# Mixing attention heads for the routed rows alone, picked by one-hot products

**Profile.** The page is one execution under the profiler, slowest core; times in us unless marked ns, Lnnn a source line. Parts: engine busy times, 40 slices in busy tenths (PEclk is TensorE's granted clock), DMA queues, the critical chain, the costliest instruction groups (busy, mean ns, idle before and its releaser), DMA issues.

```text
span 95.8 us, 2998 instructions
## 1 busy us (share of the span) xinstructions
PE 84.3 (88%) x1209; PEld 72.5 (76%) x1209; DVE 65.7 (69%) x173; ACT 48.8 (51%) x119; POOL 49.2 (51%) x70
## 2 busy tenths in 40 slices
PE   3997999999998997999989999999999999994300
PEld 2366999998876776979879699979999999872200
DVE  4858786749866849888636799699447665668520
ACT  0446670051345584478759447990737934255400
POOL 7702256542505999992992496988203351014410
PEclk9999999999999999999999999999999999999965
DMA  1999899999970532100000000000000000100121
GB/s 16 383 386 343 164 329 216 248 304 282 261 272 10 142 86 58 42 24 0 7 0 7 0 3 7 0 0 0 0 0 7 0 0 4 54 0 0 27 87 50
DMA packets 9581, 9.15 MB, mean 95 GB/s; under 512 B 3552, under 2 KB 8544, under 8 KB 9568
## 3 DMA queue, kind: packets, MB, share of 16 engines
q1 hardware_dynamic: 8704, 8.05, 29.4%
q10 hardware_dynamic: 816, 0.79, 2.4%
q0 software_dynamic: 48, 0.13, 0.5%
HBM read 7.65 MB, written 0.52 MB: 85 GB/s over the span
## 4 chain that ended last, share of the span: by engine, by line
PE 65%; DVE 11%; POOL 9%; issue 5%; ACT 4%; POOLq 1%; DVEq 0%
PE bank L375 32%; PE bank L367 11%; PE bank L430 5%; POOL ternary_space L1441 4%; PE bank L468 4%; PE bank L480 4%; PE bank L494 3%; PE bank L590 2%; ACT early_r L821 2%; DVE early L1228 2%; POOL fw_in L1496 2%; PE bank L617 1%; POOL early_r L1459 1%; DVE x L1212 1%; PE bank L511 1%
## 5 line engine op out<-in xcount | busy, mean ns | idle before, releaser
L375 PE MATMUL bank<-early_r 128*128 128x256 f32 x88 | 12.3, 288 | 1.3 <-ACT early_r L981 0.8
L375 PEld LDWEIGHTS bank<-early_r 128*128 128x128 f32 x88 | 11.1, 190 | 2.0 <-ACT early_r L981 1.2
L375 PE MATMUL bank<-late_r,w_hi 128*128 128x256 f32 x64 | 11.6, 286 | 0.0
L948 ACT ACTIVATE ff_space<-bank,b1c 128x256 f32<-128x256 f32 x16 | 8.0, 500 | 6.7 <-PE bank L375 6.7
L844 ACT ACTIVATE early<-turned_rows 128x64 f32<-128x64 f32 x16 | 4.1, 255 | 10.7 <-DVE turned_rows L1065 10.6
L375 PEld LDWEIGHTS bank<-late_r,w_hi 128*128 128x128 f32 x64 | 9.3, 189 | 0.1
L367 PE MATMUL bank<-cst,early 128*128 128x128 f32 x44 | 7.9, 295 | 1.1 <-DVE early L1303 1.0
L1419 POOL TENSOR_TENSOR rstd<-var,neg_half 128x1 f32<-128x1 f32 (+1 forms) x7 | 4.7, 672 | 7.7 <-DVE var L1079 4.0
L375 PE MATMUL bank<-w_hi,early_r 128*128 128x256 f32 x40 | 8.3, 286 | 0.0
L1027 DVE TENSOR_TENSOR early_r<-bank,early_r 128x512 fp32r<-128x512 f32 x10 | 6.6, 686 | 2.2 <-ACT early_r L821 2.0
L367 PEld LDWEIGHTS bank<-cst,early 128*128 128x128 f32 x44 | 5.3, 148 | 3.4 <-issue 1.5
(11 more groups left out here) (165 smaller groups left out, 222.0 us busy)
## 6 DMA issues: line engine op xcount, KB each, us to landing
ff_space<-in_L_attn_W_dram SPq DMA_DIRECT2D x2, 1024.0 KB, 8.4
early<-in_x_dram SPq DMA_DIRECT2D x3, 512.0 KB, 6.2
early<-in_L_tok_W_dram ACTq DMA_DIRECT2D x3, 256.0 KB, 3.5
x<-in_L_tok_pos_emb_dram SPq DMA_DIRECT2D x4, 128.0 KB, 7.0
out_dram<-early SPq DMA_DIRECT2D x4, 128.0 KB
cst<-in_consts_dram SPq DMA_DIRECT2D x1, 456.0 KB, 7.3
blocks<-k_rows SPq DMA_DIRECT2D x3, 128.0 KB, 3.7
a_in<-in_L_attn_A_dram SPq DMA_DIRECT2D x1, 256.0 KB, 6.9
```

Source lines behind the costliest of these rows:

```text
L375: ins = nc.tensor.matmul(dst, lhs[i][a], rhs[i][b], start=first and n == 0, stop=last and n == len(passes) - 1, skip_group_check=check)
L948: ins = nc.scalar.activation(dst, bank[j % 4][:, (j // 4) * D:(j // 4 + 1) * D], ACT.Gelu, bias=b1c[:, j:j + 1])
```

**Timings so far.**

| What | Value |
|---|---|
| Time, median of 3 runs | 98.36 us (96.97 to 99.14) |
| Profiled execution, its time and span | 97.61 us, 95.8 us |
| TensorE, VectorE, ScalarE, GpSimd busy | 88%, 69%, 51%, 51% |
| TensorE in the chain that ended last | 65% of the span |
| TensorE busy from 38 to 44 us, and from 44 to 48 us | 6.00 of 6.00 us, 4.00 of 4.00 us |
| TensorE busy from 63.2 to 82.4 us | 19.20 of 19.20 us |
| Four transposes of 128x128 (a probability half) | 0.66 us |
| Four full-precision products of 128x256 (`mix_states(2)` and one more like it have 2) | 1.03 us |
| Sixteen skip products (`mix_skip(1)`) | 0.63 us |
| TensorE's wait for the ternary weights at 37.1 us | 0.5 us |
| VectorE from the first tile mixed (50.95 us) to the turn that follows both tiles | to 53.51 us |

**Task.**

```python
scores = (x @ Wg)[..., 0] + bg[0]
_, idx = jax.lax.top_k(scores, 4)               # T * 0.25
mask = zeros((B, T), bool).at[arange(B)[:, None], idx].set(True)
xn = layernorm(x, ln1_w, ln1_b)
# q has 16 heads of 16 features, k and v one head for all
att = softmax(q @ swapaxes(kk, -1, -2) / sqrt(hd))
attn_out = (att @ vv).transpose(0, 2, 1, 3).reshape(B, T, D) @ Wo
def step(h, xt):
    h = tanh(h @ A.T + xt @ Wb)
    return h, h @ Wc + Dp * xt
deep_out = attn_out + ssm_out                   # ssm_out: ys of the scan over T
x2 = residual + deep_out * m + residual * skip_gate * (1.0 - m)
xn2 = layernorm(x2, ln2_w, ln2_b)
out = x2 + gelu(xn2 @ W1 + b1) @ W2 + b2
# then: h = LN(h + out); LN(h + quantised(h @ Hadamard) @ ternary(weight).T)
```

**Change tried.** Each image has 4 routed tokens, so 128 slots in all. The rank of each token within its image (already computed for the mask) is spread to the rows of the head outputs by a product (`rank_products`), turned into one-hot columns (`pick_matrix`), and eight products pick the routed rows' heads, in place of the eight transposes. Two products with Wo mix the 128 slots, and one product for each tile spreads them back (`place_mixed`) with a one-hot matrix (`place_matrix`). The constants grow by 185 columns. The order of the calls changes on TensorE, ScalarE and VectorE.

```diff
+            def rank_products():
+                nc.tensor.matmul(rank_of_row, rank_spread.rearrange("b q c t -> b (q c t)"), group_of_batch,
+                                 start=False, stop=True, skip_group_check=True)
+                nc.tensor.matmul(rank_of_slot, of_batch, rank[:, :],
+                                 start=False, stop=True, skip_group_check=True).then_inc(rank_done, 1)
-            def heads_to_features(n):
+            def pick_heads(n):
                 pe.wait_ge(o_rows_ready, n + 1)
+                pe.wait_ge(pick_ready, 1)
                 for i in range(4):
-                    ins = tr(bank[6 + n][:, i * P:(i + 1) * P], head_rows[:, n, i * P:(i + 1) * P])
-                ins.then_inc(o_done, 1)
+                    ins = nc.tensor.matmul(bank[6 + n][:, i * 32:(i + 1) * 32], head_rows[:, n, i * P:(i + 1) * P],
+                                           pick[:, 4 * n + i].rearrange("p e r -> p (e r)"), start=True, stop=True)
+                ins.then_inc(picked_done, 1)
+            def mix_picked():
+                for c in range(C):
+                    ins = nc.tensor.matmul(mixed_slots, picked[:, c], wo_in[:, c], start=(c == 0), stop=(c == C - 1),
+                                           skip_group_check=True)
+                ins.then_inc(mixed_done, 1)
+            def place_mixed(t, last=True):
+                slots = place[:, TPT * t:TPT * (t + 1)].rearrange("p t b -> p (t b)")
+                ins = nc.tensor.matmul(mix_dst(t), slots, y_rows, start=False, stop=last, skip_group_check=True)
-            def mix_heads(t, last=True):
-                for c in range(C):
-                    for k in range(TPT):
-                        ins = nc.tensor.matmul(mix_dst(t)[B * k:B * k + B], oT[:, :, c, TPT * t + k], wo_in[:, c], start=False,
-                                               stop=(last and c == C - 1), skip_group_check=True)
...
             scores(0)
-            ternary_transposes()
             scan_step(7)
             scores(1)
             scan_step(8)
+            ternary_transposes()
+            rank_products()
             mix_states(1)
+            probs_to_keys(0)
+            mix_skip(1)
+            probs_to_keys(1)
+            attend(0)
             scan_step(9)
-            mix_skip(1)
-            probs_to_keys(0)
+            attend(1)
+            pick_heads(0)
             scan_step(10)
-            probs_to_keys(1)
+            pick_heads(1)
             scan_step(11)
-            attend(0)
+            mix_picked()
             scan_step(12)
-            attend(1)
-            heads_to_features(0)
             mix_states(2)
-            heads_to_features(1)
+            place_mixed(0)
+            place_mixed(1)
             scan_step(13)
-            mix_heads(0)
-            mix_heads(1)
-            mix_heads(2)
+            place_mixed(2)
+            place_mixed(3, last=False)
             scan_step(14)
-            mix_heads(3, last=False)
             scan_step(15)
...
ScalarE:
             tanh_step(7)
+            tanh_step(8)
+            exp_half(0)
             copy_after(tern_T, 1, ternT_hi[:].rearrange("p k n -> p (k n)"), bank[3][:, :], ternT_hi_s)
-            exp_half(0)
-            tanh_step(8)
             exp_half(1)
+            copy_after(pT_done, 1, pT[:, 0:512], bank[6][:, :], pT_ready)
+            copy_after(pT_done, 2, pT[:, 512:1024], bank[7][:, :], pT_ready)
+            mask_by_row()
             tanh_step(9)
-            mask_by_row()
-            copy_after(pT_done, 1, pT[:, 0:512], bank[6][:, :], pT_ready)
+            copy_after(picked_done, 1, picked_part(0), picked_heads(0), picked_act)
+            down_weights_hi(0)
             tanh_step(10)
-            copy_after(pT_done, 2, pT[:, 512:1024], bank[7][:, :], pT_ready)
+            gated_rows(0)
+            gated_rows(1)
             tanh_step(11)
-            down_weights_hi(0)
-            gated_rows(0)
+            copy_after(mixed_done, 1, y_rows, mixed_slots, mixed_act)
             tanh_step(12)
-            gated_rows(1)
             down_weights_hi(2)
-            heads(0)
-            nc.scalar.copy(had[:].rearrange("p k n -> p (k n)"), hadamard).then_inc(had_ready, 1)
+            nc.scalar.activation(table[:, :], neg_half[:, 0:1], ACT.Gelu)
             tanh_step(13)
-            nc.scalar.activation(table[:, :], neg_half[:, 0:1], ACT.Gelu)
...
-            for j in range(FJ):
+            gelu(0, 0)
+            nc.scalar.copy(had[:].rearrange("p k n -> p (k n)"), hadamard).then_inc(had_ready, 1)
+            for j in range(1, FJ):
                 gelu(0, j)
...
VectorE:
+            def pick_matrix():
+                n_is = step(nc.vector.tensor_tensor(is_rank[:], rank_of_row.unsqueeze(2).to_broadcast([P, groups, TOPK]),
+                                                    ranks.unsqueeze(1).to_broadcast([P, groups, TOPK]), ALU.is_equal))
+                after(n_is)
+                nc.vector.tensor_tensor(pick, is_rank[:].unsqueeze(2).to_broadcast([P, groups, pairs, TOPK]),
+                                        pair_of_row.unsqueeze(1).unsqueeze(3).to_broadcast([P, groups, pairs, TOPK]),
+                                        ALU.mult).then_inc(pick_ready, 1)
+            def place_matrix():
+                nc.vector.scalar_tensor_tensor(place, rank_of_slot.unsqueeze(2).to_broadcast([P, T, B]), slot_rank,
+                                               slot_of_batch.unsqueeze(1).to_broadcast([P, T, B]),
+                                               ALU.is_equal, ALU.mult).then_inc(place_ready, 1)
...
-            turn(6)
             after(n)
             after(step(nc.vector.tensor_tensor(eq[:], eq[:], earlier[0:B].rearrange("b (t s) -> b t s", s=T), ALU.mult)))
...
             nc.vector.tensor_scalar(m_bt[:, :], rank[:, :], TOPK - 0.5, None, ALU.is_lt).then_inc(ranked, 1)
+            nc.vector.tensor_tensor(rank_spread[:], rank[:, :].unsqueeze(1).unsqueeze(2).to_broadcast([B, NT, C, T]),
+                                    place_of_batch.unsqueeze(2).unsqueeze(3).to_broadcast([B, NT, C, T]),
+                                    ALU.mult).then_inc(rank_ready, 1)
+            turn(6)
             turn(7)
             shift(0, shift_max(0))
             turn(8)
             shift(1, shift_max(1))
+            n_sum0 = sums(0)
+            pick_matrix()
+            n_sum1 = sums(1)
+            scale_heads(0, n_sum0)
             turn(9)
-            n_sum0 = sums(0)
+            scale_heads(1, n_sum1)
             turn(10)
-            n_sum1 = sums(1)
+            picked_features(1)
+            place_matrix()
             turn(11)
             dve.wait_ge(mask_rows_ready, 1)
             after(n_gates)
...
-            scale_heads(0, n_sum0)
             turn(12)
-            scale_heads(1, n_sum1)
-            heads(1)
-            turn(13)
...
             add_mixed(0)
+            turn(13)
+            norm2(0)
             turn(14)
-            norm2(0)
             turn(15)
```

More of the change, by code:

```diff
@@ L51, in shape_constants @@
     spread = (np.arange(P)[:, None] % T == np.arange(P)[None, :] % T).astype(np.float32)
+    slot = np.arange(R // NT)
+    slot_batch, slot_rank = slot // TOPK, slot % TOPK
+    batch = np.arange(P)
+    of_batch = (batch[:, None] == slot_batch[None, :]) & (batch[:, None] < B)
+    group_of_batch = (batch[:, None] // NT == np.arange(B // NT)[None, :]) & (batch[:, None] < B)
+    place_of_batch = batch[:, None] % NT == np.arange(NT)[None, :]
+    row = np.arange(P)
+    pair = (row % (C * T) // T)[:, None] == (np.arange(C * NT) // NT)[None, :]
+    pair = pair & ((row // (C * T))[:, None] == (np.arange(C * NT) % NT)[None, :])
+    routing = np.concatenate([of_batch, group_of_batch, place_of_batch, slot_batch[:, None] == np.arange(B)[None, :],
+                              slot_rank[:, None], np.repeat(np.arange(TOPK)[None, :], P, 0), pair], axis=1)
     consts = np.concatenate([np.eye(P, dtype=np.float32), head / np.sqrt(HD), head, spread,
-                             np.repeat(earlier, P, 0), h], axis=1).astype(np.float32)
+                             np.repeat(earlier, P, 0), h, routing], axis=1).astype(np.float32)
     token = np.arange(R) // B
@@ L66, in sem @@
             return ctx.enter_context(nc.semaphore(name))
-        cst = sb("cst", [P, 2 * P + 2 * HPC + T * T + C * D])
+        n_routing = P + B // NT + NT + B + 1 + TOPK + C * NT
+        cst = sb("cst", [P, 2 * P + 2 * HPC + T * T + C * D + n_routing])
         o = P
@@ L77, in vit_block @@
         earlier = cst[:, o:o + T * T]
-        hadamard = cst[:, o + T * T:]
+        hadamard = cst[:, o + T * T:o + T * T + C * D]
+        o += T * T + C * D
+        of_batch = cst[0:B, o:o + P]
+        o += P
+        group_of_batch = cst[0:B, o:o + B // NT]
+        o += B // NT
+        place_of_batch = cst[0:B, o:o + NT]
+        o += NT
+        slot_of_batch = cst[:, o:o + B]
+        o += B
+        slot_rank = cst[:, o:o + 1]
+        o += 1
```

(92 more changed lines are left out.)

**Estimate beforehand.** The 16-step recurrence, with TensorE's other work between, was taken as the bound; the new order's delays outspend the 2.2 us shed, step 15 moves from 54.1 to 57.5 us, the rest about 3 us: 101.3 us, between 98.6 and 102.9.

**Outcome.** New time over old: 1.0389, so slower.

The changed kernel takes 101.58 us (median of 4 runs, 101.24 to 103.23) where the kernel before takes 98.59 us (4 runs). The ratio is 1.0389, 95% interval 1.0196 to 1.0581: slower, near the 101.3 us that were forecast. The ratios and intervals here compare fast runs alone, since some executions of one kernel are over 1.5% slower than its fastest, so they are not the quotients of the medians. Timed again, the ratio was 1.0357, 1.0281 to 1.0434.

What follows compares the result with a forecast made beforehand.

Steps and rivals of the forecast that it cites:

- the recurrence bounds this part, and nothing behind it has slack: Scan of 16 steps with TensorE's work between: step 15 starts near 57.5 us instead of 54.1, the rest shifts about 3 us.
- attention and transposes ahead of step 9 push it to 44.9 us: Transposes, skip product, first attend and rank products placed ahead of step 9 move its start from 41.2 to about 44.9 us.
- the row scalings ahead of the tanh of step 11 stall the scan: Two row scalings of 0.5 us need gate rows made only after VectorE turns step 11: about 1.2 us of stall.
- turn 13 waits for two tiles of mixing: Turn 13 waits for all mixing and moments of two tiles, 2.6 us, about 1.8 us of it exposed.
- turn 14 waits for the norm's roots, which stand on GpSimd behind late work: Turn 14 waits for row norms; their roots follow GpSimd work released at about 50 us instead of 45.08; wait not sized.
- ranking ahead of turn 6 could bring step 7 earlier: Ranking before turn 6 brings step 7 earlier, as the 0.5 us wait for the ternary weights is gone.
- the scenario on the other side: Step 7 earlier, stalls overlapping TensorE's picks, and the shed 2.2 us coming through give 96.2 us; faster by over 2%: 0.14.
- TensorE sheds about 2.2 us: On TensorE, 4.0 us of Wo products and 1.4 us of transposes go, about 3.2 us of new products come.

**Why the prediction came out right, and which step of it was wrong.**

**The main cause.** The changed kernel is slower because its new order of calls makes the recurrence wait, and because its new products are more work for TensorE, not less. Between the first scores and the last state products it takes 23.11 us instead of 19.15 us. Of those 3.96 us, 2.63 us are TensorE standing idle (3.49 instead of 0.86 us) and 1.33 us are more busy time (19.62 instead of 18.29 us). Of the 1.33 us, 0.91 us go with the new products; 0.42 us appear with the old products in the new order too. Order and operations were run apart, and each costs by itself:

- The order alone: with the old mixing put into the new order the kernel took 1.0304 times the kernel before, with 3.35 us of idle time in that stretch.
- The waits: the kernel before, with only the turns, the row scalings and the norm rows moved as the change has them, took 1.0498 times its time, with 4.18 us idle. That overstates them, for 1.39 us of it stand ahead of step 15 (0.43 us there in the changed kernel), behind the load of the Gelu table, which the change itself puts ahead of tanh 13. In the changed kernel, the same calls moved out of the way brought idle down from 3.49 to 1.87 us and the ratio from 1.0357 to 1.0263 (intervals 1.0281 to 1.0434 and 1.0211 to 1.0316, which overlap slightly).
- The operations alone: the new mixing in the old order took 1.0221 times the kernel before, with 1.06 us more work and 1.29 us more idle.

The prices overlap: the order alone lengthens this part by 2.91 us, the operations alone by 2.35 us, both together by 3.96 us.

**That the recurrence bounds this part, and nothing behind it has slack: held.** Step 15 started at 57.61 us for a forecast of 57.5 us, and what follows the last state products' start took 40.70 us for 40.60 us before.

**That attention and transposes ahead of step 9 push it to 44.9 us: held.** It started at 44.50 us, from 41.21 us. Counted from the first scores, which came 0.46 us sooner than before, that is 8.91 us for a forecast of 8.85 us.

**That the row scalings ahead of the tanh of step 11 stall the scan: held.** The forecast was 1.2 us. ScalarE waited 2.00 us for the gate rows, which VectorE makes after turn 11. Turn 11 was done at 49.82 us and its tanh started at 50.84 us, so the recurrence lost about 1.0 us; TensorE stood idle for 0.77 us of it, ahead of step 12.

**That turn 13 waits for two tiles of mixing: held.** VectorE went from 53.36 us through two tiles to the turn at 55.92 us. The forecast had 1.8 us of it exposed. Turn 12 started 0.50 us after its step, turn 13 started 2.24 us after its step, so the recurrence lost about 1.7 us; TensorE stood idle for 1.07 us of it, ahead of step 14.

**That turn 14 waits for the norm's roots, which stand on GpSimd behind late work: the late work held, the wait didn't show.** The late gate rows released GpSimd at 50.07 us instead of 45.08 us (50 forecast). But turn 14 started 0.52 us after its step, as turn 12 did after 0.50 us. This chain ended last only once the other waits were moved away; then the low halves of weights (2.45 us) and the roots (1.12 us) stood on it.

**That ranking ahead of turn 6 could bring step 7 earlier: wrong.** This was the step of the scenario on the other side. Turn 6 came at 37.23 us instead of 35.86 us, and TensorE waited 1.16 us ahead of step 7, more than twice the 0.5 us for the ternary weights that the change took away there. Step 7 started 2.21 us after the first scores, where it had started 2.13 us after them. The ternary transposes (0.66 us) that used to stand there are paid ahead of step 9 instead.

**That TensorE sheds about 2.2 us: wrong, and in sign.** The sum priced picks like the transposes, 0.17 us each, and a 128x256 product at 0.26 us, reading a row of four instructions as four products. A full-precision product stands as two instructions in the trace: a pick took 0.27 us (four in 1.08 us), a 128x256 product about 0.54 us (two pairs of spreads took 1.03 and 1.13 us), and the two rank products 0.75 us where 0.2 us were forecast. The new products take 6.2 us where 5.3 us went away.

The Trainium skill, "FP8 and Floating Point Precision", section "TensorE Precision Notes", says that a true FP32 product makes four passes through the array. This case's trace agrees with it roughly: 0.54 us against 0.12 us for a product of the same size in one pass (48 in 5.79 us) is 4.5 times as long. In short groups the difference is smaller: with the spreads in the reduced-precision one-pass form of float32, a pair of them took 0.50 and 0.58 us, about half of 1.03 and 1.13 us.

**Why the total was right all the same.** Partly by luck. Eight picks and the first two spreads ran between steps with no wait to hide them, and there the price was too low by about 1.4 us (an estimate: 8 times 0.10 us and twice 0.28 us). The Wo products and the last two spreads ran while the recurrence waited anyway, so their price cost little. Against that, the two waits were 0.2 and 0.1 us shorter than forecast, and the wait of turn 14, for which the prediction gives no size, didn't come. Counted from the first scores, step 15 came at 22.02 us for a forecast of 21.45 us; that the scores came 0.46 us sooner brought the two clock times together. Last, the forecast added about 3 us to 98.36 us, while the kernel before took 97.2 to 97.7 us in three later timings, and the changed kernel was 3.55 us above it when timed again.

**What to carry to other kernels.**

When a change trades many products for fewer, count instructions and passes in a row before dividing its time by the products in the source. And price the order of the calls by itself: in a recurrence that runs over three engines, a call put ahead of a turn or a tanh delays the step that waits for it, unless another wait covers it. Here two row scalings ahead of one tanh cost the recurrence 1.0 us, while ranking ahead of turn 6, put into the kernel before with TensorE's order untouched, left step 7 where it was (2.12 us after the first scores, 2.13 us without it). Saved work is not saved time where a wait takes it over: with picks and spreads in the reduced-precision one-pass form TensorE had 2.19 us less work between the first scores and the last state products, and this part got only 0.84 us shorter, as idle time rose by 1.35 us.

**What the runs showed of the hardware that was not expected.**

Less work on TensorE made the kernel slower, and the loss stands where its clock fell. With the picks and spreads in the reduced-precision one-pass form and nothing else changed, the kernel took 1.0543 times the kernel before (1.0457 to 1.0629), against 1.0357 (1.0281 to 1.0434) in full precision on the same chip. From 54.30 to 58.30 us TensorE was busy 1.71 of 4.00 us at a granted clock of 1.00. From 58.30 to 61.83 us, from the last state products into the feed-forward part, it was busy throughout and the granted clock was 0.52, near the lower of its two levels (1.2 of 2.4 GHz). Four instructions of 128x256 took 2.05 us there where they take 1.13 us at the full clock. From 58.30 us to the end this kernel took 42.40 us, where the changed kernel took 40.70 us for the same part. With the turns, row scalings and norm rows moved out of the way as well it was the same: busy 1.79 of the 4.00 us from 52 to 56 us, then 0.57 from 57.01 to 60.20 us. In the changed kernel itself the clock stayed at 1.00 through the stretch from the first scores to the last state products, and what follows took 40.70 us for 40.60 us before, so the clock has no part in the measured loss.

The Trainium skill, "TensorE: Matmul & The Clock Gate", section "Part 1: The HAM clock gate (the "warmup" mystery)", says of the half-rate state that "activity releases the throttle". The trace agrees: after the products without a pause from 58.30 to 61.83 us, the granted clock was 1.00 again from 61.83 to 64.00 us.
